# A fused language-model block on one core: GpSimd masks the exponentials, value products come two steps later in pairs, VectorE multiplies odd expert tiles, and maxima start inside the block loop

### What is the reference?

```python
h = _L0_tok_ref(x, shared_embedding, hash_weights_table)   # einsum over two gathered rows
h = h + _L0_attn_ref(_layernorm(h), Q, E)
h = h + _L0_ffn_ref(_layernorm(h), ...)

# _L0_attn_ref
Omega = jnp.einsum('bti,hij,buj->bhtu', r_prime, Q, r_prime) * jnp.tril(ones)
r = jnp.einsum('bhtu,hij,buj->bti', Omega, E, r_prime)

# _L0_ffn_ref
q, k, v = ...                                   # rms norm, products, rotary angles on q and k
scores = jnp.einsum('bhtd,bhsd->bhts', q, k) / jnp.sqrt(HD)
scores = jnp.where(causal, scores, -1e30)
y = jnp.einsum('bhts,bhsd->bhtd', jax.nn.softmax(scores, axis=-1), v)
x = x + y @ wo.T
flat = _rmsnorm(x, ln2_w).reshape(-1, Cx)
weights = ...                                   # top two of softmax(flat @ router_w.T), normalized
for e in range(NE):
    hh = jax.nn.silu(flat @ w1[e].T) * (flat @ w3[e].T)
    out = out + weights[:, e:e + 1] * (hh @ w2[e].T)
return x + out.reshape(Bx, Tx, Cx)
```

### Which lines change?

1. Attention steps: the mask matmul on the diagonal is gone; GpSimd zeroes the masked exponentials of the 128 x 128 edges of all four heads in one instruction for each of the 32 diagonal steps. The exponentials have four buffers in turn, not two, and the value products are issued for two steps together, every second step, two and three steps after their scores.
2. Expert tiles: gates and down products are issued in runs of 4, 4 and 3 tiles for each block, where they went by twos. The multiplication of the odd tiles with the shares moves from GpSimd to VectorE; there are 8 slots for its results, not 6. Events of the last block beside the tiles come at later tiles.
3. Block loop: the 11 units of the first attention block and 2 of the second are issued in passes 3 to 7 of the loop, on bank 4, and the row of maxima of the first block is turned and sent in the last pass. Ahead of the steps stand now 25 units in all (before: 23), 12 of them after the loop's own. The second-half norm is split in two, `post_rows` after the next embedding's work, and some orders in the loop are exchanged.

```diff
+        weights = [pexp[:, 0, :, :], pexp[:, 1, :, :], late_shares[:, :, :], hu]
+        hh_tiles = [pexp[:, 1, s, :] for s in range(NH)] + [pexp[:, 0, s, :] for s in (2, 3)] + [spent[:, s * BLK:(s + 1) * BLK] for s in range(2)]
...
-        EARLY = 12
-        FROM_CHUNKS = (2, 4, 6, 8)
+        EARLY = 3
+        BESIDE = {3: [(0, 1), (1, 2), (2, 3)], 4: [(3, 4), (4, 5), (5, 6)], 5: [(6, 7), (7, 8), (8, 9)],
+                  6: [(9, 10), (10, U_END[0])], 7: [None, (11, 12), (12, 13)]}
+        FROM_CHUNKS = (13, 15, 17, 19, 21)
...
+        RUNS = [[n * NKT + j for j in run] for n in range(NBLK) for run in ((0, 1, 2, 3), (4, 5, 6, 7), (8, 9, 10))]
...  GpSimd
+            def edge(g):
+                i, s = STEPS[g]
+                off = (s - TPB * REACH[i]) * P
+                edge = weights[g % len(weights)][:, :, off:off + P]
+                pool.wait_ge(exp_ok, at(g, NH, NH))
+                nc.gpsimd.affine_select(out=edge, in_=edge, compare_op=ALU.is_ge, fill=0.0,
+                                        base=0, pattern=[[0, NH], [1, P]], channel_multiplier=-1).then_inc(edge_ok, 1)
...
             for q in range(NBLK * NKT):
                 n = q // NKT
+                if q % 2 == 0:
...
+                    tt(hh_tiles[q % SLOTS], hu[:, q % HU, :], share_tiles[n], ALU.mult).then_inc(hh_ok[0], 1)
...  ScalarE, steps
-                    wait(act, pv_ok, at(g - 2))
-                    a.activation(pexp[:, g % 2, h, off:], score_bank(g, h)[:, off:], ACT.Exp,
+                    wait(act, pv_ok, at(g - len(weights)))
+                    a.activation(weights[g % len(weights)][:, h, off:], score_bank(g, h)[:, off:], ACT.Exp,
                                  scale=float(HD) ** -0.5).then_inc(exp_ok, 1)
...  VectorE, block loop
+                units_beside(n, 0)
                 omega_mask(n, 0)
                 if n > 1:
                     rest_of_middle(n - 2)
+                units_beside(n, 1)
                 if n:
                     post_input(n - 1)
                 omega_mask(n, 1)
+                units_beside(n, 2)
                 if n + 1 < NBLK:
                     prep_embed(n + 1)
+                    if n:
+                        post_rows(n - 1)
                     prep_norm(n + 1)
...
-            maxima(FROM_CHUNKS[0], FROM_CHUNKS[2])
+            maxima(FROM_CHUNKS[1], FROM_CHUNKS[3])
             post_add(NBLK - 1)
             post_mean(NBLK - 1)
-            maxima(FROM_CHUNKS[2], FROM_CHUNKS[3])
-            maxima(FROM_CHUNKS[3], U_END[0])
-            maxima(U_END[0], U_END[0] + EARLY)
+            maxima(FROM_CHUNKS[3], U_END[1])
+            maxima(U_END[1], U_END[1] + EARLY)
...  VectorE, expert tiles
-                wait(dve, hh_ok, at(q - HU))
+                if q % 2 and q >= HU:
+                    dve.wait_ge(hh_ok[0], at((q - HU) // 2))
                 v.tensor_tensor(hu[:, q % HU, :], sg[:, q % 2, :], bank[2 * (q % GATES) + 1], ALU.mult).then_inc(hu_ok, 1)
+                if q % 2:
+                    dve.drain()
+                    dve.wait_ge(shares_ok, at(q // NKT))
+                    wait(dve, w2_done, at(q - SLOTS))
+                    v.tensor_tensor(hh_tiles[q % SLOTS], hu[:, q % HU, :], share_tiles[q // NKT], ALU.mult).then_inc(hh_ok[1], 1)
+                    dve.drain()
...  TensorE, block loop
+                if n == NBLK - 1:
+                    first_row()
+                units_beside(n, 0)
                 omega(n, 0, 0)
...
+                units_beside(n, 1)
                 omega(n, 1, 0)
                 omega(n, 1, 1)
+                from_chunk(n, 0)
                 if n:
                     turn_h(n - 1)
-                from_chunk(n, 0)
+                units_beside(n, 2)
+                first_states(n, 1)
+                second_states(n, 1)
                 if n:
                     qk_products(n - 1)
...  TensorE, steps
                 last = mm(dst[:, off:], Ks[:, batch_blocks(i) + s // TPB, h // 2, s % TPB * P:(s % TPB + 1) * P],
-                          Qs[:, BLOCKS[i], h, off:], start=True, stop=(d < 0))
-                if d >= 0:
-                    last = mm(dst[:, off:off + P], identb[:, :], neg_s_gt_t[:, :], start=False, stop=True)
+                          Qs[:, BLOCKS[i], h, off:], start=True, stop=True)
...
-                if g:
-                    weigh(g - 1)
+                if g > 1 and g % 2:
+                    weigh(g - 3)
+                    weigh(g - 2)
...  TensorE, expert tiles
+            for k, run in enumerate(RUNS):
+                for q in run:
+                    gates(q)
+                    events(TILE_EVENTS["pe"][q])
+                if k:
+                    downs(RUNS[k - 1])
+            downs(RUNS[-1])
```

More of the change, by code:

```diff
@@ L93, in program @@
         rows = sb("rows", [P, NT, 3], U32)
-        emb = sb("emb", [P, RING, TPB, 2, C])
+        emb = sb("emb", [P, RING + 1, TPB, 2, C])
         embw = sb("embw", [P, RING, TPB, 2])
@@ L142, in program @@
         rden = sb("rden", [P, TPB, NH])
-        y_all = sb("y_all", [P, NT, C])
+        y_all = sb("y_all", [P, 2, TPB, C])
         xT = products
@@ L155, in program @@
         mhalf = sb("mhalf", [P, 1])
-        share_tiles = [rp_wt[:, i, :] for i in range(BPS)] + [sb(f"share{i}", [P, BLK])[:, :] for i in range(BPS, NBLK)]
+        late_shares = sb("late_shares", [P, NBLK - BPS, BLK])
+        share_tiles = [rp_wt[:, i, :] for i in range(BPS)] + [late_shares[:, i, :] for i in range(NBLK - BPS)]
         spread = [hn[:, :, :], t2[:, :, :, :].rearrange("p t s c -> p t (s c)")]
@@ L160, in program @@
         hu = emb[:, :, :, :, :].rearrange("p r t s c -> p r (t s c)")
-        hh_tiles = [pexp[:, 1, s, :] for s in range(NH)] + [pexp[:, 0, s, :] for s in (2, 3)]
+        spent = Vn[:, :, :].rearrange("p n w -> p (n w)")
+        hh_tiles = [pexp[:, 1, s, :] for s in range(NH)] + [pexp[:, 0, s, :] for s in (2, 3)] + [spent[:, s * BLK:(s + 1) * BLK] for s in range(2)]
+        weights = [pexp[:, 0, :, :], pexp[:, 1, :, :], late_shares[:, :, :], hu]
         HU, SLOTS = RING, len(hh_tiles)
@@ L171, in program @@
         var_r, sum_r = sem("var_r"), sem("sum_r")
-        sd_r = [sem(f"sd_r{i}") for i in range(2)]
+        sd_r = [sem(f"sd_r{i}") for i in range(3)]
         squared = sem("squared")
@@ L190, in program @@
         st_ps, exp_ok, pv_ok = sem("st_ps"), sem("exp_ok"), sem("pv_ok")
+        edge_ok = sem("edge_ok")
         yT_ok, yn_ps, yn_ok = sem("yT_ok"), sem("yn_ps"), sem("yn_ok")
@@ L198, in program @@
         shares_ps, shares_ok = sem("shares_ps"), sem("shares_ok")
-        gu_ps, sg_ok, hu_ok, hh_ok, w2_done = sem("gu_ps"), sem("sg_ok"), sem("hu_ok"), sem("hh_ok"), sem("w2_done")
+        gu_ps, sg_ok, hu_ok, hh_ok, w2_done = sem("gu_ps"), sem("sg_ok"), sem("hu_ok"), [sem("hh_even"), sem("hh_odd")], sem("w2_done")
         eT_ok, en_ps, fin_ok = sem("eT_ok"), sem("en_ps"), sem("fin_ok")
@@ L208, in program @@
         STEPS = [(i, s) for i in range(NBLK) for s in range(TPB * (REACH[i] + 1))]
+        EDGES = [g for g, (i, s) in enumerate(STEPS) if s >= TPB * REACH[i]]
         LAST = [max(g for g, (i, _) in enumerate(STEPS) if i == k) for k in range(NBLK)]
@@ L262, in plan_units @@
             due = [(max(LAST[j - 1] - 3, 1), U_END[j]) for j in range(1, NBLK)]
-            done, out = U_END[0] + EARLY, []
+            done, out = U_END[1] + EARLY, []
             for g in range(len(STEPS)):
@@ L296, in plan_banks @@
             for u in range(IN_STEP[0][0]):
-                give(u, u % 2 if u < FROM_CHUNKS[2] else u % 4 if u < U_END[0] else (3, 4, 5)[u % 3])
+                give(u, 4 if u < FROM_CHUNKS[0] else u % 2 if u < FROM_CHUNKS[3] else 2 + u % 2 if u < U_END[1] else 3 + u % 3)
             for g in range(len(STEPS)):
@@ L337, in put_norm @@
         def put_norm(i):
-            put("norm", i, act=LAST[i] + 1)
-            turned = free_step(LAST[i] + 2)
+            put("norm", i, act=LAST[i] + 2)
+            turned = free_step(LAST[i] + 3)
             put("norm", i, pe=turned, dve=turned + 1)
@@ L385, in program @@
                     put(name, 1, dve=kept + 3 + d)
-        FINISH_AT = 5
+        RUNS = [[n * NKT + j for j in run] for n in range(NBLK) for run in ((0, 1, 2, 3), (4, 5, 6, 7), (8, 9, 10))]
+        FINISH_AT = 7
         TILE_EVENTS = {e: [[] for _ in range(NBLK * NKT)] for e in ("pe", "act", "dve", "pool")}
@@ L394, in beside @@
                 TILE_EVENTS[engine][g].append((name, i))
[L396 to L405, removed]
+        beside("norm", 7, pe=3, dve=3)
+        beside("y_turn", 7, pe=7, act=7)
+        beside("y_product", 7, pe=10)
+        beside("y_sum", 7, dve=10)
+        beside("root", 7, pool=10)
+        beside("x_norm", 7, dve=12)
+        beside("x_turn", 7, pe=14, act=14)
+        beside("x_product", 7, pe=18, act=18)
+        beside("top_logits", 2, dve=19)
+        beside("top_exp", 2, act=20)
         for d, name in enumerate(TOP_TWO):
```

(105 more changed lines are left out.)

13 lines of the change are left out of this document (5 added, 8 removed).

### Where does the old version spend its time?

The page is one execution under the profiler, slowest core; times in us unless marked ns, Lnnn a source line. Parts: engine busy times, 40 slices in busy tenths (PEclk is TensorE's granted clock), DMA queues, the critical chain, the costliest instruction groups (busy, mean ns, idle before and its releaser), DMA issues.

```text
span 583.4 us, 10760 instructions
## 1 busy us (share of the span) xinstructions
PE 516.8 (89%) x3656; PEld 224.9 (39%) x3656; DVE 414.6 (71%) x815; ACT 305.2 (52%) x625; POOL 244.1 (42%) x251
## 2 busy tenths in 40 slices
PE   0079999998968898999999989999999999999997
PEld 0055555555534353435344334333233333333332
DVE  6556888888769888798988999872208588645543
ACT  2035556445432564557556756667984644444442
POOL 6775777770031002022120020020208778887885
PEclk9999999999987998999999999999999999999999
DMA  3410233332220000001000000000000000000000
GB/s 59 119 19 13 69 102 88 107 105 65 75 90 17 3 1 2 2 1 47 17 3 2 1 1 1 2 2 2 0 2 2 0 10 9 11 9 10 10 1 18
DMA packets 18429, 15.97 MB, mean 27 GB/s; under 512 B 9800, under 2 KB 14664, under 8 KB 18376
## 3 DMA queue, kind: packets, MB, share of 16 engines
q1 hardware_dynamic: 14896, 13.05, 8.0%
q0 software_dynamic: 3072, 2.14, 2.3%
q10 hardware_dynamic: 408, 0.10, 0.1%
HBM read 11.77 MB, written 3.41 MB: 26 GB/s over the span
## 4 chain that ended last, share of the span: by engine, by line
PE 62%; DVE 17%; POOL 6%; issue 6%; ACT 4%; DVEq 3%; DMA 1%; POOLq 0%; ACTq 0%; SPq 0%
PE ps L1495 10%; PE ps L1374 10%; PE ps L1287 9%; PE ps L1359 8%; DVE mxc L954 7%; PE ps L1510 5%; POOL pexp L574 4%; PE ps L1186 3%; PE ps L1244 2%; PE ps L1235 2%; DVE pexp L885 2%; PE ps L1163 2%; PE ps L1174 2%; PE ps L1203 1%; PE ps L1210 1%
## 5 line engine op out<-in xcount | busy, mean ns | idle before, releaser
L733 ACT ACTIVATE pexp<-ps 128x512 f32<-128x512 f32 (+3 forms) x320 | 155.9, 536 | 91.4 <-PE ps L1359 46.1
L954 DVE TENSOR_REDUCE mxc<-ps 128x1 f32<-128x512 f32 (+2 forms) x280 | 172.0, 670 | 25.3 <-PE ps L1287 11.4
L1287 PE MATMUL ps<-Ks,Qs 96*128 96x512 bf16 (+3 forms) x320 | 107.1, 365 | 13.4 <-DVE mxc L954 12.5
L1359 PE MATMUL ps<-Qs,Ks 99*128 99x512 bf16 (+3 forms) x320 | 105.5, 353 | 0.5 <-ACT pexp L733 0.2
L1151 DVE TENSOR_TENSOR emb<-pexp,ps 128x512 f32<-128x512 f32 x88 | 59.8, 687 | 60.6 <-ACT pexp L751 50.3
L1495 PE MATMUL ps<-products,w 64*128 64x512 f32 x352 | 90.2, 622 | 0.5 <-DVE emb L1151 0.4
L751 ACT ACTIVATE pexp<-ps 128x512 f32<-128x512 f32 x88 | 52.4, 597 | 69.6 <-PE ps L1495 64.9
L516 POOL TENSOR_SCALAR var<-var 128x4 f32<-128x4 f32 x8 | 1.6, 204 | 203.7 <-DVE var L1027 203.7
L1374 PE MATMUL ps<-pexp,Vn 128*32 128x512 f32 (+3 forms) x640 | 75.5, 544 | 2.2 <-ACT hT L691 1.3
L484 POOL DMA_INDIRECT emb<-table,rows x64 | 63.0, 984 | 19.5 <-issue 19.5
L574 POOL TENSOR_TENSOR pexp<-emb,rp 128x512 f32<-128x512 f32 x44 | 57.2, 1325 | 32.2 <-DVE emb L1151 32.0
(11 more groups left out here) (194 smaller groups left out, 624.9 us busy)
## 6 DMA issues: line engine op xcount, KB each, us to landing
Qs<-qk_parts SPq DMA_DIRECT2D x48, 64.0 KB
qk_parts<-qkp SPq DMA_DIRECT2D x8, 288.0 KB, 2.5
csb<-cos SPq DMA_DIRECT2D x8, 192.0 KB, 2.7
csb<-sin SPq DMA_DIRECT2D x8, 192.0 KB, 2.9
Ks<-qk_parts SPq DMA_DIRECT2D x48, 32.0 KB
emb<-table,rows POOLq DMA_INDIRECT x64
out<-fin SPq DMA_DIRECT2D x8, 128.0 KB, 1.9
w<-w SPq DMA_DIRECT2D x2, 352.0 KB, 5.2
```

Source lines behind the costliest of these rows:

```text
L733: a.activation(pexp[:, g % 2, h, off:], score_bank(g, h)[:, off:], ACT.Exp, scale=float(HD) ** -0.5).then_inc(exp_ok, 1)
L954: v.tensor_reduce(mxc[:, h:h + together, t, c], unit_bank(u)[:, 0:together * w].rearrange("p (h s) -> p h s", s=w), AX, ALU.max).then_inc( ...
L1287: last_mm = mm(dst, Qs[0:KSC, BLOCKS[j], h + i, t * P:(t + 1) * P], Ks[0:KSC, batch_blocks(j) + c, (h + i) // 2, 0:w], start=True, stop=(c ...
L1359: last = mm(dst[:, off:], Ks[:, batch_blocks(i) + s // TPB, h // 2, s % TPB * P:(s % TPB + 1) * P], Qs[:, BLOCKS[i], h, off:], start=True, ...
```

### What were the times without the change?

| | |
|---|---|
| time before, median of 3 (lowest, highest) | 584.85 us (582.74, 584.85) |
| the profiled execution: its own time, its span | 585.15 us, 583.4 us |
| mean granted TensorE clock | 0.985 |
| busy, share of span: TensorE matmul / VectorE / ScalarE / GpSimd | 89% / 71% / 52% / 42% |
| block loop with the first units; attention steps; expert tiles, about | 28 to 178; 178 to 435; 435 to 583 us |

### What did the forecast say?

The prediction took TensorE to set the pace nearly everywhere, idling only behind the block loop, with VectorE next. Gains of 10 us (attention), 6 (expert tiles) and 4 (loop) made 20 us less: 565 us, range 553 to 579.

### Did it help?

The edit cost 4.0% of the run time.

The changed kernel took 609.98 us (median of 4 runs, 605.84 to 611.56) against 584.85 us before (582.74 to 586.21): a ratio of 1.0402, 95% interval 1.0348 to 1.0456. It is slower by 4%, where 565 us had been forecast. The profiled execution spans 603.8 us at a mean granted clock of 0.965; it is the fastest of the four (605.84 us), and the other three ran at 0.954 to 0.957. Times here are medians of all runs; ratios leave out the runs over 1.5% above the fastest of the same kernel.

A forecast was written before the change was run, and what follows sets the result against it.

The forecast's parts named there:

- the pairs: Attention steps: value products of two steps together save 40 bf16/f32 changes at 0.1 to 0.2 us, 4 to 8 us gained.
- 10 us counted of 14: Attention steps: mask matmuls and paired value products together, 14 us gained, counted as 10 because VectorE is near its limit.
- 128 mask matmuls: Attention steps: dropping them from TensorE, 0.06 us each, gives back about 7.7 us.
- The expert tiles: Expert stage: fewer rounds give 7 us, VectorE's added product may take a part; counted as 6 us gained.
- VectorE's multiplication of the odd tiles: Expert tiles: VectorE's added product, 0.6 us for two tiles, may take a part of the 7 us.
- The fewer rounds of gates and down products: Expert tiles: about 22 fewer rounds of two changes give 7 us.
- The price of a round: Expert tiles: two changes between gates and down products, about 0.15 us on one side, 0.15 to 0.2 on the other.
- The loop: Block loop and tail: units moved into the loop and a shorter gap, counted as 4 us gained.
- the 13 units in the loop: Block loop: they cost perhaps 4 us, while 11 fewer units in the tail give 6 to 7 us.
- 2 from the clock: Behind the block loop: a shorter gap may spare part of the low clock, 2 us.
- The other side: VectorE becomes the limit in loop and expert tiles, and the clock stays low longer: 590 us; chance of slower 0.07.
- the 20 us of the sum: Whole kernel: attention 10, expert tiles 6 and loop 4 us gained, 20 us less.

The follow-up runs named there:

- the two faulty parts undone together: Changed kernel with value products issued one step at a time and all multiplications by the shares on GpSimd: 579.55 us, ratio 0.9848 to the kernel before.

### Why was the prediction wrong?

**The main cause.** The change issues the value products of two attention steps in every second step. With this alone undone the kernel took 588.26 us, and as changed 609.98: the pairs cost 21.7 us. In the attention stage they cost 23.1 us (271.8 against 248.7). The prediction had counted them as a gain of 4 to 8 us, for fewer changes between bf16 and f32 products. That step failed in its sign. The saving on TensorE was there: two steps' value products took 1.85 us together and 1.00 each by themselves, about 0.15 us a pair. What the prediction left out is what the order does to the other engines. It took TensorE for the pace and met VectorE's limit with a discount (10 us counted of 14), but VectorE has to reduce the products for the row maxima, which TensorE writes between the scores, out of at most three PSUM banks, and was busy 25.71 of 30 us in these steps. With pairs, step times alternate between 4.56 and 2.42 us (3.38 and 3.37 before). In the short step TensorE is stopped until VectorE frees a bank; in the long one VectorE, with at most three products of 0.69 us to work on, waits. Its idle time ahead of the maxima rose from 17.7 to 30.0 us, and is 11.7 with single steps. Splitting the pair within its step left this nearly as it was (26.7 us of waits, 605.74 us in all), so it is not the unbroken piece that costs; the uneven steps are left as the cause.

**The clock.** The waits bring a second loss. In the changed attention stage TensorE spent 36.8 us at half clock in seven spells, in the kernel before 10.3 us in two. Windows of 1 us of the changed kernel (the column before the last two is the granted clock, the first busy time TensorE's):

```profile
215.00:216.00 1.00, 0.00 (x0) 0.00 (x0) 0.91 (x3) 0.46 (x1) 0.00 (x0) 1.00 0.00 0
216.00:217.00 1.00, 0.94 (x3) 0.22 (x3) 1.00 (x2) 0.32 (x1) 0.00 (x0) 1.00 0.00 0
217.00:218.00 1.00, 0.78 (x4) 0.24 (x4) 1.00 (x3) 0.28 (x1) 0.00 (x0) 0.65 0.00 0
218.00:219.00 1.00, 1.00 (x4) 0.40 (x4) 0.89 (x2) 0.27 (x1) 0.00 (x0) 0.50 0.00 0
...
224.00:225.00 1.00, 1.00 (x11) 0.76 (x10) 0.40 (x1) 0.18 (x1) 0.00 (x0) 0.94 0.00 0
```

TensorE idles, waiting for a maximum, and then runs at 1.2 GHz until 224. With the value products one step at a time there were 27 us less of it, which can be worth 13.5 of the 23.1 us at most, if all of it stood on TensorE's path. Two other runs with about 17 us less at half clock do not agree on the share: with the pair split in its step the stage was 2.8 us shorter, with the mask matmuls back 6.1 us, although TensorE had 128 matmuls more. The exact share is open. The Trainium skill, on the page TensorE: Matmul & The Clock Gate, section "A second HAM failure mode: psum-queue depth-cycling", describes the pattern: short idling of TensorE between groups of matmuls that cycle through PSUM banks makes the clock go up and down between its two levels. The trace agrees, with its seven spells, though not every such wait brought one: behind 1.30 us of idling at 196.1 us the clock stayed at full speed.

**The masks.** The prediction gave 7.7 us back for 128 mask matmuls, 0.06 us each. With single steps the runs bear this out: the stage is 8.9 us shorter than before (248.7 against 257.6), TensorE is busy 8.2 us less in it (233.79 against 241.98), and GpSimd's masking, 0.63 us each, is waited for 0.4 us in all. The four buffers and two units fewer are in these 8.9 us too; a kernel with single steps and the mask matmuls was not run. With the pairs in place there is no gain: with the mask matmuls back the kernel took 608.73 us, and 609.98 without them, and the stage took 265.7 and 271.8.

**The expert tiles.** The prediction counted 6 us gained; the stage lost 6.6. Two terms failed. VectorE's multiplication of the odd tiles was priced at 0.6 us for two tiles, and about 1 us in all; it cost 9.4 us of the stage (154.6 us against 145.2 with all multiplications on GpSimd, the whole 596.91 us against 609.98). The operation takes 0.69 us alone but 1.14 us beside GpSimd's, and the router's top-two operations of 0.2 us take up to 1.25. The fewer rounds of gates and down products were priced at 7 us and brought 2.6 to 2.8: 157.2 against 154.6 us with VectorE's multiplication, 148.0 against 145.2 without it. The price of a round was right where nothing disturbs it: gates and down products of four tiles took 3.66 and 1.87 us, those of two 1.92 and 1.00, so 0.31 us less for four tiles, where 0.30 to 0.35 had been assumed. What was put at nothing is the waiting: ahead of the gates TensorE waited 3.6 us for VectorE with the runs of four and 0.4 before, without any multiplication on VectorE.

**The loop.** The prediction expected the 13 units in the loop to cost 4 us, 6 to 7 to come back behind it, and 2 from the clock. Measured: the last pass began 8.0 us later (152.5 against 144.6 us), twice the cost counted, and from there to the first score it took 24.9 us, not 33.3. The net was 0.4 us where about 4 had been counted. TensorE waited 3.0 us for the next block's input in the last passes (0.2 before). And this is the changed kernel's fastest run: in three of the other traces with this loop the first score came only at 184.0 to 186.4 us, with four spells at half clock. The medians lie 25.1 us apart and the two traces 20.4; slower loops of this kind may be the rest, but the slower runs have no trace. Why there and not in the others was not tried.

**The other side.** The prediction did name VectorE as the way to lose, with 590 us, and gave it 7%. It placed the loss in the work added to VectorE, which explains the expert stage, and missed that the order of TensorE's work alone could starve it. With the two faulty parts undone together the kernel took 579.55 us, 1.5% faster than before (0.9762 to 0.9933). So the rest of the change does pay, though less than the 20 us of the sum; of it only the runs of four were measured by themselves (2.6 to 2.8 us).

### What carries over to other kernels?

When one engine feeds two others through a few banks, keep each step's mix of work even: issuing two steps' products together took 1.85 us where two times 1.00 had been taken, and this saving of about 0.15 us a pair cost 23 us in the stage, where the banks hold only three products of 0.69 us of the other engine's work. Before counting a saving on the busiest engine, look at how busy the second is and how much it can have in stock. And price a VectorE operation with two SBUF operands by what it takes beside GpSimd's, here 1.14 us and not 0.69.

### What did the runs show of the hardware?

A VectorE operation with two SBUF operands does not run beside a GpSimd `tensor_tensor`: with 64 elements it took 1.10 us, against 0.22 alone, and ended 0.08 us behind GpSimd's. The product of the silu with a PSUM bank stayed at 0.69 us throughout, beside GpSimd's operation too. The Trainium skill, page SBUF — State Buffer, section "SBUF: two separate sides", calls the shared pair "an **exclusive lock**, not a bandwidth split"; by that rule, which names VectorE operations with two SBUF inputs, the trace agrees.

TensorE's clock fell to half in a stage in which it was busy for 91% of the time. In the changed kernel six of the seven spells came behind a wait of 1.3 to 2.2 us for VectorE or a DMA, and one behind three waits of 0.2 to 0.35 us; each lasted 3 to 7 us.
